# A PSUM ring of three bank pairs in place of six banks, with row maxima taken by query halves

## The diff under test

The ring becomes three pairs of banks. A score use now holds two heads (two matmuls), and one exponential reads both banks; a maximum use holds both key halves, and one reduction over both axes gives the maximum, so the combination is gone. The three-part split and its small matmuls and copies go by two heads and one half of the queries. Maxima run as one sequence over all units: 16 of 192 pairs during the convolution (before: 48 halves, that is 24 pairs' worth), and then two pairs in each of steps 0 to 87; the last 8 steps have none. The order in a step is: scores of pair 0, maximum, projections, scores of pair 1, maximum, value products of the step before, row matmuls, projections. The tables of the work beside are set anew; the diff leaves them out.

```diff
-RING = 6
+RING = 3
+GROUP = 2 * HB
+MAXIMA = HALVES * HALF_MAXIMA
+LEAD, LAG = 2, 1
+CONV_MAXIMA = HALF_MAXIMA + 2 * LEAD
+def step_max(g):
+    return range(min(2 * g + CONV_MAXIMA, MAXIMA), min(2 * g + 2 + CONV_MAXIMA, MAXIMA))
+def step_parts(g):
+    return [n // GROUP for n in step_max(g) if n % GROUP == GROUP - 1]
+def step_rows(g):
+    return step_parts(g - LAG) if g >= LAG else []
...
 def step_uses(u, s):
-    ahead, more = ([f"max{u + 1}.{n}" for n in some] for some in next_max(u, s))
-    rows = row_uses(*heads_in(u, s))
-    order = ahead + (rows if s == 0 else [])
-    for j in range(GH):
-        order += [f"s{u}.{s}.{j}"] + more[j:j + 1]
-    return order + more[GH:] + (rows if s else [])
+    g = u * STEPS + s
+    one, two = ([f"max{n}" for n in step_max(g) if n % 2 == k] for k in range(2))
+    return [f"s{u}.{s}.0"] + one + [f"s{u}.{s}.1"] + two + [f"rows{r}" for r in step_rows(g)]
...
-        ring = psum("ring", [128, RING, 512])
-        BANKS = {f"T{n}": ring[:, n:n + 1, :] for n in range(RING)}
+        ring = psum("ring", [128, 2 * RING, 512])
+        BANKS = {f"D{n}": ring[:, 2 * n:2 * n + 2, :] for n in range(RING)}
...
-            def maxima(u, n):
+            def maximum(n):
...
                 free(use)
-                mm(half(use)[0:KB, :], stack[i][0:SROWS, 0, h, qb * KB:(qb + 1) * KB],
-                   stack[i][0:SROWS, 1, h, cols(hf)]).then_inc(full[slot(use)], 1)
+                for hf in range(2):
+                    last = mm(both(use)[0:KB, hf, :], stack[i][0:SROWS, 0, h, qb * KB:(qb + 1) * KB],
+                              stack[i][0:SROWS, 1, h, cols(hf)])
+                last.then_inc(full[slot(use)], 1)
...
-            def scores(u, s, j):
+            def scores(u, s, pair):
...
-                mm(half(use)[0:KB, :], stack[i][:, 1, h, kb * KB:(kb + 1) * KB],
-                   stack[i][:, 0, h, cols(qh)]).then_inc(full[slot(use)], 1)
+                for e in range(2):
+                    h = GH * g + 2 * pair + e
+                    last = mm(both(use)[0:KB, e, :], stack[i][:, 1, h, kb * KB:(kb + 1) * KB], stack[i][:, 0, h, cols(qh)])
+                last.then_inc(full[slot(use)], 1)
...
-            def exps(u, s, j):
+            def exps(u, s, pair):
...
-                nc.scalar.activation(P[n % NP][:, j % 2, :], half(use)[0:KB, :], ACT.Exp, scale=SCALE).then_inc(read[slot(use)], 1)
+                nc.scalar.activation(P[n % NP], both(use)[0:KB], ACT.Exp, scale=SCALE).then_inc(read[slot(use)], 1)
...
-            def reduce_rows(u, n):
+            def reduce_rows(n):
...
-                nc.vector.tensor_reduce(rm[u % 2][:, n // 2, n % 2:n % 2 + 1], half(use)[0:KB, :], AX.X,
-                                        ALU.max).then_inc(read[slot(use)], 1)
...
-                    nc.vector.tensor_tensor(whole, whole, other, ALU.max).then_inc(maxima_ready, 1)
+                nc.vector.tensor_reduce(rm[k % 2][:, r:r + 1], both(use)[0:KB], AX.XY, ALU.max).then_inc(read[slot(use)], 1)
```

More of the change, by code:

```diff
@@ L47 @@
 STEPS = 2 * NB
-PAIRS = GH * NB
-MAXIMA = 2 * PAIRS
-HEAD_MAXIMA = 2 * NB
-RING = 6
+HALVES = 2 * UNITS
+HALF_MAXIMA = GH * HB
+GROUP = 2 * HB
+MAXIMA = HALVES * HALF_MAXIMA
+RING = 3
 NP = 4
@@ L100 @@
 PIECES = ("q", "qp", "k", "kp", "v")
-FIRST_AT = {"mean.0": 49, "var.0": 54, "q.0": 64, "qp.0": 65, "k.0": 70, "kp.0": 68, "v.0": 65, "mean.1": 103, "var.1": 108,
-            "q.1": 113, "qp.1": 116, "k.1": 129, "kp.1": 129, "v.1": 129}
+FIRST_AT = {"mean.0": 49, "var.0": 55, "q.0": 65, "qp.0": 66, "k.0": 78, "kp.0": 75, "v.0": 66, "mean.1": 107, "var.1": 110,
+            "q.1": 115, "qp.1": 119, "k.1": 124, "kp.1": 128, "v.1": 128}
 CONSTS_AT = 54
-MAX0_AT, MAX0_TAPS = 149, 41
-ROWS_AFTER = 9
+MAX0_AT, MAX0_TAPS = 151, 43
+ROWS_AFTER = 6
+LEAD, LAG = 2, 1
+CONV_MAXIMA = HALF_MAXIMA + 2 * LEAD
 def unit(u):
@@ L115, in first_max, with rows_table @@
     lo, hi = (min(max(0, at - MAX0_AT), MAX0_TAPS) for at in (t, t + 1))
[L116 to L125, removed]
+    return range(lo * CONV_MAXIMA // MAX0_TAPS, hi * CONV_MAXIMA // MAX0_TAPS)
+def step_max(g):
[4 more added lines that the diff above has]
+    return step_parts(g - LAG) if g >= LAG else []
+FIRST_GROUPS = range(CONV_MAXIMA // GROUP)
+def rows_table():
     table = {}
@@ L128, in heads_table, with first_rows @@
         for n in first_max(t):
-            if n in ends:
-                table.setdefault(min(t + ROWS_AFTER, 2 * B * TAPS), []).append(ends[n])
-    return table
[L134 to L163, removed]
+            if n % GROUP == GROUP - 1:
+                table.setdefault(min(t + ROWS_AFTER, 2 * B * TAPS), []).append(n // GROUP)
+    return table
+FIRST_ROWS = rows_table()
+def first_rows(t):
+    return FIRST_ROWS.get(t, [])
 def first_chain(t):
@@ L194 @@
 PE_AT = (
[7 rows of a table removed]
[7 rows of a table added]
      "move.2": (20, 1), "move.3": (22, 0), "resid.0": (1, 0), "resid.1": (2, 0)},
[3 rows of a table removed]
[3 rows of a table added]
 )
 DVE_AT = (
[5 rows of a table removed]
[5 rows of a table added]
      "resid.1": (2, 0)},
[2 rows of a table removed]
[2 rows of a table added]
 )
 ACT_AT = (
[3 rows of a table removed]
[3 rows of a table added]
      "q.1": (6, 1), "k.1": (7, 0), "high.1": (7, 0), "middle.1": (8, 1)},
     {"inverse.0": (0, 1), "tokens.0": (4, 1), "inverse.1": (5, 0), "tokens.1": (6, 0), "exp": (10, 0),
[5 rows of a table removed]
[5 rows of a table added]
 )
 POOL_AT = (
[L230 to L235, removed]
+    {"normalise.0": (2, 0), "normalise.1": (5, 0), "rest.0": (5, 1), "low.0": (5, 1), "rest.1": (11, 0),
+     "low.1": (13, 0)},
+    {"normalise.0": (-3, 1), "rest.0": (3, 0), "low.0": (6, 1), "normalise.1": (4, 1), "rest.1": (6, 1),
+     "low.1": (6, 1)},
+    {"normalise.0": (5, 0), "normalise.1": (7, 1), "scatter": (20, 0)},
+    {"normalise.0": (-2, 1), "normalise.1": (2, 0), "scatter": (6, 1)},
 )
@@ L262 @@
 GATE_STEPS, HOT_STEP, SLOT_STEP, EXPERT_STEP = 21, 6, 15, 21
-def row_uses(u, heads):
-    return [f"rows{u}.{j}.{hf}" for j in heads for hf in range(2)]
 def step_uses(u, s):
-    ahead, more = ([f"max{u + 1}.{n}" for n in some] for some in next_max(u, s))
-    rows = row_uses(*heads_in(u, s))
-    order = ahead + (rows if s == 0 else [])
-    for j in range(GH):
-        order += [f"s{u}.{s}.{j}"] + more[j:j + 1]
-    return order + more[GH:] + (rows if s else [])
+    g = u * STEPS + s
+    one, two = ([f"max{n}" for n in step_max(g) if n % 2 == k] for k in range(2))
+    return [f"s{u}.{s}.0"] + one + [f"s{u}.{s}.1"] + two + [f"rows{r}" for r in step_rows(g)]
 def slot_uses():
@@ L285, in use @@
         if at is None:
-            at, ring = f"T{ring % RING}", ring + 1
+            at, ring = f"D{ring % RING}", ring + 1
         table[name] = (at, used.get(at, 0))
@@ L296, in slot_uses @@
         for n in first_max(t):
[L297 to L301, removed]
+            use(f"max{n}")
+        for r in first_rows(t):
+            use(f"rows{r}")
+    for r in first_rows(2 * B * TAPS):
+        use(f"rows{r}")
     for u in range(UNITS):
@@ L317, in slot_uses @@
         for t in range(TILES):
-            use(f"up{i}.{t}", f"T{t % 2}")
-            use(f"down{i}.{t}", f"T{2 + t % 2}")
+            use(f"up{i}.{t}", f"U{t % 2}")
+            use(f"down{i}.{t}", f"Y{t % 2}")
     return table
@@ L336, in before, with ring_uses @@
     return USES[name][1]
+def ring_uses(at):
+    return sum(1 for where, _ in USES.values() if where == at)
 def pair_no(u, s, pair):
@@ L374, in cols @@
             return slice(hf * HL, (hf + 1) * HL)
-        ring = psum("ring", [128, RING, 512])
-        BANKS = {f"T{n}": ring[:, n:n + 1, :] for n in range(RING)}
+        ring = psum("ring", [128, 2 * RING, 512])
+        BANKS = {f"D{n}": ring[:, 2 * n:2 * n + 2, :] for n in range(RING)}
+        BANKS |= {f"{name}{n}": ring[:, at + n:at + n + 1, :] for name, at in (("U", 0), ("Y", 2)) for n in range(2)}
         BANKS |= {"O": psum("O", [128, 1, 512]), "CV": psum("CV", [128, 1, 512])}
@@ L386, in half, with both @@
             return BANKS[slot(use)][:, 0, 0:HL]
+        def both(use):
+            return BANKS[slot(use)][:, :, 0:HL]
         K = {name: sb(name, shape) for name, shape in LOADS.items()}
@@ L393, in build @@
         xc, sq = sb("xc", [C, L]), sb("sq", [C, L])
-        rm = [sb(f"rm{n}", [KB, PAIRS, 2]) for n in range(2)]
-        rmp, minus = sb("rmp", [KB, PAIRS, C - SROWS], BF16), sb("minus", [KB, KB], BF16)
+        rm = [sb(f"rm{n}", [KB, HALF_MAXIMA]) for n in range(2)]
+        rmp, minus = sb("rmp", [KB, GH * NB, C - SROWS], BF16), sb("minus", [KB, KB], BF16)
         gt, gs = sb("gt", [KB, 6, NB, E]), sb("gs", [KB, 6, NB])
@@ L499, in build @@
         stacked = [sem(f"stacked{h}") for h in range(H)]
-        maxima_ready, rowmax_part, minus_ready = sem("maxima_ready"), sem("rowmax_part"), sem("minus_ready")
+        rowmax_part, minus_ready = sem("rowmax_part"), sem("minus_ready")
         pv_done = sem("pv_done")
```

(186 more changed lines are left out.)

## What the kernel has to compute

```python
h = tok(x, W, b)                                   # convolution as unfold + matmul: (16, 720, 128)
h = h + attn(layernorm(h))                         # 8 heads, rotary, softmax over 720 keys
h = h + ffn(layernorm(h))                          # inside: attention, layernorm, top-1 of 8 experts
# in both attentions
scores = einsum('bqhd,bkhd->bhqk', q, k) * scale
weights = softmax(scores, axis=-1)
attn = einsum('bhqk,bkhd->bqhd', weights, v)
```

## The kernel as it stood

| what | value |
|---|---|
| median of 3 runs | 537.03 us (536.8 to 537.53) |
| the profiled execution | 537.99 us, span of the slowest core 536.2 us |
| TensorE busy | 473.1 us, 88% of the span |
| VectorE busy | 321.6 us, 60% |
| ScalarE busy | 283.8 us, 53% |
| from 180 to 390 us: TensorE, VectorE, ScalarE | 93%, 73%, 75% |

### Profiler output for the unedited kernel

One profiled execution on the slowest core, in us unless ns is written; L12 is line 12 of the kernel. 1 busy time (PEld: TensorE's weight loads), 2 busy tenths in 40 slices (PEclk: granted clock), 3 DMA queues, 4 the chain that ended last, 5 costly groups with the idle time before them and its releaser, 6 DMA issues.

```text
span 536.2 us, 9574 instructions; the slowest of 8 cores (528.2 to 536.2 us)
## 1 busy us (share of the span) xinstructions
PE 473.1 (88%) x3050; PEld 320.5 (60%) x3050; DVE 321.6 (60%) x694; ACT 283.8 (53%) x683; POOL 140.3 (26%) x265
## 2 busy tenths in 40 slices
PE   6999999999998799998999998999898579791993
PEld 3998999999554344454444543444453238781983
DVE  3668247287788496774985775967852024571462
ACT  5301110101656776878778687676765574741551
POOL 3021200210623212324122341122215012344343
PEclk9999999999999999999999999999998696886897
DMA  7953401232000235001342003386001500015110
GB/s 203 299 184 90 137 4 44 54 68 45 2 2 0 56 70 159 2 1 39 72 107 70 2 9 71 69 219 122 1 2 46 131 1 6 20 40 136 43 33 24
DMA packets 22883, 36.01 MB, mean 67 GB/s; under 512 B 6092, under 2 KB 17260, under 8 KB 22738
## 3 DMA queue, kind: packets, MB, share of 16 engines
q1 hardware_dynamic: 21426, 32.31, 24.5%
q0 software_dynamic: 1408, 3.09, 2.0%
HBM read 23.45 MB, written 6.30 MB: 55 GB/s over the span
## 4 chain that ended last, share of the span: by engine, by line
PE 55%; issue 19%; DVE 9%; ACT 7%; POOL 3%; DMA 3%; SPq 1%; DVEq 1%; POOLq 0%; ACTq 0%
PE ring L594 21%; PE O L594 19%; PE CV L594 15%; DVE rm L1114 5%; ACT P L928 4%; DMA tile_rows<-sorted_rows 1%; ACT stack_second L920 1%; POOL sorted_rows L1436 1%; DMA sorted_rows<-tok_rows,slots 1%; POOL rmp L1356 1%; DMA raw<-x 1%; SPq L588 1%; ACT sums L939 1%; ACT big L920 1%; DVE sq L1077 0%
## 5 line engine op out<-in xcount | busy, mean ns | idle before, releaser
L1114 DVE TENSOR_REDUCE rm<-ring 120x1 f32<-120x360 f32 x384 | 184.6, 526 | 69.6 <-PE ring L594 65.6
L928 ACT ACTIVATE P<-ring 120x360 f32<-120x360 f32 x384 | 153.3, 476 | 56.8 <-PE ring L594 50.0
L594 PE MATMUL ring<-stack_second 96*120 96x360 bf16 (+1 forms) x384 | 99.8, 337 | 8.6 <-ACT P L928 5.3
L594 PE MATMUL ring<-big 96*120 96x360 bf16 (+1 forms) x384 | 98.9, 326 | 3.1 <-ACT P L928 2.0
L594 PEld LDWEIGHTS ring<-stack_second 96*120 96x120 bf16 (+1 forms) x384 | 48.1, 134 | 60.4 <-issue 30.6
L594 PEld LDWEIGHTS ring<-big 96*120 96x120 bf16 (+1 forms) x384 | 48.6, 132 | 42.0 <-issue 22.0
L594 PE MATMUL O<-x_parts,wch 128*128 128x360 f32 x196 | 60.4, 371 | 0.0
L1356 POOL CAST rmp<-rm 120x6 bf16<-120x6 f32 x96 | 20.2, 210 | 146.2 <-DVE rm L1123 107.0
L594 PE MATMUL CV<-x_parts,wch 128*128 128x360 f32 x196 | 52.8, 345 | 0.0
L957 ACT ACTIVATE P<-ring,b 128x120 f32<-128x120 f32 x104 | 28.9, 364 | 27.3 <-PE ring L594 26.5
L594 PE MATMUL O<-P,v_second 120*32 120x360 f32 x384 | 41.1, 501 | 1.3 <-ACT P L928 1.3
(11 more groups left out here) (148 smaller groups left out, 550.4 us busy)
## 6 DMA issues: line engine op xcount, KB each, us to landing
raw<-x SPq DMA_DIRECT2D x8, 594.0 KB, 4.0
big<-parts SPq DMA_DIRECT2D x96, 45.0 KB, 2.1
stack_second<-parts SPq DMA_DIRECT2D x96, 45.0 KB, 2.1
w<-c_w SPq DMA_DIRECT2D x16, 256.0 KB, 3.8
sorted_rows<-c_empty SPq DMA_DIRECT2D x2, 1572.2 KB, 17.3
tile_rows<-sorted_rows SPq DMA_DIRECT2D x4, 483.8 KB, 7.5
raw<-x SPq DMA_DIRECT2D x3, 540.0 KB, 3.6
big<-w_conv SPq DMA_DIRECT2D x2, 640.0 KB, 8.9
```

The costliest lines, as they stand in the source:

```text
L594: return nc.tensor.matmul(out_ap, lhsT, rhs, start=start, stop=stop, skip_group_check=True, **kw)
L928: nc.scalar.activation(P[n % NP][:, j % 2, :], half(use)[0:KB, :], ACT.Exp, scale=SCALE).then_inc(read[slot(use)], 1)
L1114: nc.vector.tensor_reduce(rm[u % 2][:, n // 2, n % 2:n % 2 + 1], half(use)[0:KB, :], AX.X, ALU.max).then_inc(read[slot(use)], 1)
```

## A guess before measuring

It took TensorE to bound the steps once VectorE no longer did: attention from 276 to 265 us, convolution about 3 us less, 14 off 537, so 523. With a little for the coarser ring it predicted 524 us, between 511 and 544.

## Timing with the edit

Change in run time: +6.1%.

The changed kernel takes 570.63 us (median of 4 runs, 568.37 to 571.26), the kernel before beside it 537.28 us. The ratio is 1.061, with a 95% interval of 1.058 to 1.064: 33 us slower. In the profiled execution the span is 568.8 us, 32.6 us more than before.

The account below looks back on a forecast made before the run.

Parts of the forecast that it names:

- TensorE becomes the limit: Attention steps: eight score matmuls and 0.81 us of value products make 2.45 us, plus projections, taken as 2.85 us a step.
- the forecast gain of 0.19 us: Attention steps with maxima: a step was to fall from 3.04 us before to 2.85 us after the change.
- The way to the other side: Fourth pair of each step waits for the first exponential's banks: 3.15 us a step, about 549 us; chance of slower 0.30.
- the base of 2.85: Attention after the change: 88 steps at 2.85 us and 8 at 1.74 were to make 265 us.
- VectorE then no longer sets the packed steps: Steps with maxima: two reductions in every step, 1.8 us of VectorE, instead of 2.5 us in packed steps.
- The costs of the wide instructions: Attention steps: the 720-wide exponential was to take about 0.80 us, the doubled reduction 0.90 us.
- where 0.30 was counted: Exponentials in attention steps: one wide instruction at 0.80 us was to replace two of 0.476, 0.95 us.
- where 3 was forecast: Convolution stage: it was to shed 16 of 48 maximum matmuls, about 3 us.
- The 1.74 us for a step without maxima: Attention steps without maxima: 1.74 us each, counted for 12 steps before the change and 8 after.
- where no change was forecast: Expert tail at the end of the kernel: it was expected not to change.

## Afterwards

### Why the prediction was wrong

It forecast 524 us, between 511 and 544; the kernel takes 570.6.

**The main cause is the ring of three pairs.** With the ring alone put back to six single banks and narrow instructions, and the new schedule of the maxima kept, the kernel took 550.4 us, 20.2 us less, and units 1 to 5 went from 196.5 back to 181.1 us (before the change 182.1). A step has four uses and the ring three pairs, so each use waits for the reader of the use three before it, and a pair is handed over as a whole: two fills of about 0.5 us, one long read (0.78 for an exponential, 0.92 for a reduction) and the 0.74 us of value products follow each other, 2.62 us in a plain step (one without projections or other work beside), where single banks took 2.24.

**The step that failed: "TensorE becomes the limit", 2.45 us of matmuls a step plus projections, hence 2.85 us.** The sum of an engine's work was taken for the time of a step, as if the ring let the readers overlap it. As a sum of work it was right: in units 1 to 5 of the changed kernel TensorE was busy for 169.9 us by the profile, whose ends are modelled, 2.83 a step. But it was idle for another 26.6 us, so a step took 3.27. Before the change it had been busy for 170.9 us and idle for 11.2; the forecast gain of 0.19 us in each of these 60 steps thus counted on no idle time at all. Even with single banks 10.6 us of it stayed, 3.02 us a step.

**The way to the other side was named, and its size was about right.** The prediction said that the second maximum takes the pair that the first exponential reads, and priced that at 3.15 us a step in place of 2.85, 549 us in all. Pairs in place of single banks cost 0.26 us a step in units 1 to 5, 0.38 in a plain one. What made its 549 too small is the base of 2.85, which no kernel here reached, and the second cause below. What it did not see is that the loop has no cheap way out: the value products and the next scores stand behind that maximum, and with the value products moved ahead of it the kernel took 570.4 us, for then a reduction stood in the loop, 2.71 us.

**"VectorE then no longer sets the packed steps" was worth next to nothing.** The maxima spread evenly, with single banks, took 181.1 us in units 1 to 5, the packed ones before 182.1. So spreading them lifted no bound worth more than 1 us.

**The costs of the wide instructions were right, their gain was not.** The 720-wide exponential took 766 ns (forecast 800), the reduction 906 (forecast 900). But the forecast set the exponential against two of 476 ns, and back to back they overlap: before, four exponentials took 1.56 us in a row, after, two wide ones take 1.43, a gain of 0.13 us for four heads where 0.30 was counted. And neither engine was full (VectorE busy for 54% of the span, ScalarE for 48%). The Trainium skill, "Perfetto Trace Analysis", Optimizing Scalar/DVE Operations, says that larger operations "can improve throughput if the engine is saturated"; here ScalarE was idle for 1.19 us of a plain step of the changed kernel, and the trace agrees that the condition was not met.

**A second cause was not foreseen: GpSimd's queue, at least 10 us.** By query halves a split of row maxima into three parts now comes in every third step and in unit 7 too, and it waits for maxima of its own step. A normalisation and the first image's scatter (the sorting of its tokens by expert) stood behind such splits in GpSimd's order; ScalarE waited 4.7 us for the one, and the other started 9.1 us after its slots were written. With these two moved ahead of the splits, and nothing else changed, the kernel took 560.5 us, 10.2 less. More of the loss lies in the same queue. With both causes undone TensorE still waits 5.2 us in unit 7 for the last split, which now stands behind the scatter. In the first step of unit 0, 7.5 us where it was 3.3, the changed kernel waits 2.2 us for a split behind a fill of 4.9 us that GpSimd does just before; the kernel before has no such wait there.

**The smaller terms.** From its first tap to its last the convolution took 121.4 us on every core before and 119.3 after: 2.1 us shorter, where 3 was forecast. It does not show in the start of the first value products, because the taps begin 14.0 to 17.5 us into the run on the cores of either kernel, and 2.0 us later on the slowest core after than on the slowest before. The 1.74 us for a step without maxima was read from one step; unit 7, which had no others before, took 35.1 us for eleven of them, 3.2 each, so this term was too small. From the start of the last value products to the end it took 93.1 us, 4.3 less, where no change was forecast; this was not tried.

Open: with both causes undone the kernel took 543.4 us, still 0.8% above before. Unit 0 (44.0 us, before 42.4) and unit 7 (42.5, before 35.1), whose first four steps now hold maxima, keep part of the loss. The two waits for splits in GpSimd's queue are in the traces; that moving these as well would give the rest back was not run. Nor was it run how the ring's 20.2 us divide between the pairs and the longer reads of the wide instructions.

### What to carry to other kernels

Before banks are merged into larger hand-overs, count the uses in a step against the buffers, and follow each buffer's loop, fill, read, refill, with whatever stands between them in the in-order queues; the step is at least the longest such loop, here 2.62 us, and not only the busiest engine's sum, here 2.24. Moving a piece of work from one gap to another is no cure when the other gap lies on a loop too. And when a recurring job on a quiet engine comes more often or later, look at what stands behind it in that engine's queue.

### What the runs showed of the hardware

Value products of two heads take as long as those of four (0.73 and 0.74 us): split in halves, they cost twice the time of TensorE, and the kernel took 617.6 us.

A stall of TensorE can cost more than itself. After the 4.4 us of standing still in unit 6 of the changed kernel the next value products took 1.43 us instead of 0.81, at a granted clock of 0.50 (407 to 412 us): of the two levels, 1.2 and 2.4 GHz, the lower one. In the stretches around the two long waits the granted clock was 0.86 (400 to 425 us) and 0.76 (448 to 476 us), against 1.00 from 376 to 400 us.
